# Softmax row sums in a fused attention and sparse FFN block: one add of probability tiles on GpSimd, half the ones-matmuls on TensorE, one VectorE step placed a group later

**Trace summary.** One profiled execution on the slowest core, in us unless ns is written; L12 is line 12 of the kernel. 1 busy time (PEld: TensorE's weight loads), 2 busy tenths in 40 slices (PEclk: granted clock), 3 DMA queues, 4 the chain that ended last, 5 costly groups with the idle time before them and its releaser, 6 DMA issues.

```text
span 158.0 us, 2929 instructions; the slowest of 8 cores (156.9 to 158.6 us)
## 1 busy us (share of the span) xinstructions
PE 152.6 (97%) x1213; PEld 119.9 (76%) x1213; DVE 114.9 (73%) x164; ACT 83.3 (53%) x112; POOL 42.0 (27%) x38
## 2 busy tenths in 40 slices
PE   7999999999999999999999999999999999999993
PEld 2357876876767676656566888999899999988892
DVE  0675557998982769778777488897897989689522
ACT  1567966565476996687501298736583530430200
POOL 5237836699999910000001100000000000000000
PEclk9999999999999999999999999999999999999999
DMA  4899999800196002960029930591520000000003
GB/s 95 209 256 376 357 271 302 274 8 0 38 247 250 2 4 56 245 232 6 4 46 324 290 137 0 141 314 80 159 111 0 0 0 4 0 2 0 0 0 133
DMA packets 6076, 19.65 MB, mean 124 GB/s; under 512 B 816, under 2 KB 1072, under 8 KB 5808
## 3 DMA queue, kind: packets, MB, share of 16 engines
q1 hardware_dynamic: 5440, 18.48, 38.0%
q10 hardware_dynamic: 624, 0.99, 2.6%
HBM read 18.95 MB, written 0.52 MB: 123 GB/s over the span
## 4 chain that ended last, share of the span: by engine, by line
PE 87%; DVE 8%; ACT 2%; issue 1%; POOL 0%; POOLq 0%
PE quad L621 8%; PE last L490 8%; DVE neg_max L968 6%; PE bank L445 4%; PE quad L625 4%; PE bank L297 4%; PE bank L298 3%; PE quad L426 3%; PE bank L299 3%; PE quad L376 2%; PE quad L604 2%; PE last L604 2%; PE bank L604 2%; PE last L602 2%; PE bank L602 2%; PE bank L601 2%
## 5 line engine op out<-in xcount | busy, mean ns | idle before, releaser
L968 DVE TENSOR_REDUCE neg_max<-quad 128x4 f32<-128x2048 f32 x8 | 18.4, 2294 | 2.8 <-PE quad L376 2.7
L735 ACT ACTIVATE gu_hi<-gu_raw 128x1024 fp32r<-128x1024 f32 x16 | 16.3, 1051 | 0.0
L490 PE MATMUL last<-warm 128*128 128x512 bf16 x45 | 13.4, 450 | 1.0 <-POOL warm L661 1.0
L702 POOL TENSOR_TENSOR gu_lo<-gu_raw,gu_hi 128x1024 fp32r<-128x1024 f32 x6 | 14.2, 2398 | 0.0
L674 POOL TENSOR_TENSOR rstd<-var_eps,neg_half 128x1 f32<-128x1 f32 x6 | 3.6, 594 | 36.4 <-DVE var_eps L937 36.4
L678 POOL TENSOR_TENSOR wqk_lo<-wqk_raw,wqk_hi 128x512 fp32r<-128x512 f32 x8 | 11.2, 1417 | 6.5 <-ACT wqk_hi L735 4.7
L985 DVE TENSOR_TENSOR gu_lo<-gu_raw,gu_hi 128x1024 fp32r<-128x1024 f32 x10 | 11.9, 1219 | 0.5 <-ACT gu_hi L735 0.5
L799 ACT ACTIVATE probs<-quad 128x1024 f32<-128x1024 f32 x11 | 10.9, 1022 | 2.3 <-PE quad L430 1.7
L621 PE MATMUL quad<-dn_lo,hT_hi 128*128 128x512 f32 x28 | 10.9, 390 | 0.0
L621 PE MATMUL quad<-dn_hi,hT_hi 128*128 128x512 f32 x28 | 10.9, 390 | 0.0
L888 ACT ACTIVATE h_abs<-h 128x512 f32<-128x512 f32 x6 | 3.8, 632 | 12.9 <-DVE h L1125 12.9
(11 more groups left out here) (211 smaller groups left out, 443.0 us busy)
## 6 DMA issues: line engine op xcount, KB each, us to landing
gu_raw<-w_gu_in SPq DMA_DIRECT2D x16, 512.0 KB, 8.4
dn_raw<-w_down_in SPq DMA_DIRECT2D x8, 512.0 KB, 7.3
wqk_raw<-w_qk_in SPq DMA_DIRECT2D x3, 512.0 KB, 12.1
wv_raw<-w_v_in SPq DMA_DIRECT2D x1, 1024.0 KB, 15.3
wo_raw<-w_o_in SPq DMA_DIRECT2D x1, 1024.0 KB, 22.4
y<-x_in SPq DMA_DIRECT2D x2, 256.0 KB, 5.2
x_other<-x_in ACTq DMA_DIRECT2D x2, 256.0 KB, 5.9
wqk_raw<-w_qk_in SPq DMA_DIRECT2D x2, 256.0 KB, 9.8
```

Of the source, the lines that this page charges most:

```text
L490: nc.tensor.matmul(bank[:], warm[:], warm[:].unsqueeze(1).to_broadcast([P, 4, P]), start=True, stop=True)
L702: nc.gpsimd.tensor_tensor(piece(WLO, s, p), piece(RAW, s, p), piece(WHI, s, p).bitcast(F32), ALU.subtract).then_inc(lo_done[s, *p], 1)
L735: return nc.scalar.activation(dst, src, ACT.Copy)
L968: nc.vector.tensor_reduce(neg_max[:, g, t, 0:P:HD], quad[:], AX.X, ALU.max, negate=True)\
```

**Timings so far.**

| what | us |
| --- | --- |
| median of 3 runs | 160.6 (160.36 to 160.76) |
| profiled execution, its own time | 160.62 |
| span of the cores in it | 156.9 to 158.6 |
| TensorE matmul busy, core with span 158.0 | 152.6 (97%) |
| VectorE busy | 114.9 (73%) |
| ScalarE busy | 83.3 (53%) |
| GpSimd busy | 42.0 (27%) |

**Task.**

```python
q, k, v = (_split(lora_linear(x, W, b, Bm, Am)) for each of q, k, v)   # 16 heads of 32, 512 tokens
scores = jnp.einsum('bhqd,bhkd->bhqk', q, k) * SCALE
attn = jax.nn.softmax(scores, axis=-1)
out = jnp.einsum('bhqk,bhkd->bhqd', attn, v)
...
return lora_linear(out, Wo, bo, Bo, Ao)
```

**Patch.** GpSimd gets a loop over the first three groups: it waits for both `add_probs` of the group and adds the second tile of `p_sum` to the first, in place. `sums` runs once for a group, on that one tile, with the odd batch, behind the new semaphore `folded`. `oT_lo_part(g - 1)`, which stood behind `normalise_o(g - 1)`, now stands one group later, between the two `add_probs` calls (group 0), and behind the last `p_fold` (group 1).

```diff
-            def sums(g, i):
-                if i == 0:
-                    pe.wait_ge(added, 2 * (g + 1))
+            def sums(g):
+                pe.wait_ge(folded, g + 1)
                 for j in range(GH):
                     mm = nc.tensor.matmul(ps_o[g % 2][j * HD:(j + 1) * HD, Q:2 * Q], ones[:, 0:HD],
-                                          p_sum[g % 2][:, j, i * Q:(i + 1) * Q], start=i == 0, stop=i == KH - 1)
-                if i == KH - 1:
-                    mm.then_inc(sum_ready, 1)
+                                          p_sum[g % 2][:, j, 0:Q], start=True, stop=True)
+                mm.then_inc(sum_ready, 1)
...
                 weigh(b - 1)
-                sums(b // 2 - 1, b % 2)
+                if b % 2:
+                    sums(b // 2 - 1)
...
             for p in GU_PIECES[0:2]:
                 lo_part(1, p)
+            for g in range(G - 1):
+                pool.wait_ge(added, 2 * (g + 1))
+                nc.gpsimd.tensor_tensor(p_sum[g % 2][:, :, 0:Q], p_sum[g % 2][:, :, 0:Q], p_sum[g % 2][:, :, Q:KH * Q], ALU.add)\
+                    .then_inc(folded, 1)
...
             for g in range(G - 1):
                 add_probs(g, 0)
+                if g >= 2:
+                    oT_lo_part(g - 2)
                 add_probs(g, 1)
                 if g:
                     normalise_o(g - 1)
-                    oT_lo_part(g - 1)
                 else:
                     weight_o_lo(1)
                     for p in GU_PIECES[2:]:
...
                 .then_inc(added, 1)
+            oT_lo_part(G - 3)
             normalise_o(G - 2)
             normalise_o(G - 1)
```

More of the change, by code:

```diff
@@ L194, in block_kernel @@
         s_ready, exp_done, pv_done = sem("s_ready"), sem("exp_done"), sem("pv_done")
-        added = sem("added")
+        added, folded = sem("added"), sem("folded")
         sum_ready, sum_kept, recip_col_done, recip_done = (sem("sum_ready"), sem("sum_kept"), sem("recip_col_done"),
```

**Estimate beforehand.** Between 60 and 79 us the chain of waits was taken to lie almost wholly on TensorE. 1.4 us lost and some waits more, less 0.5 gained, made about 1.1 us later: 161.6 us, range 159.9 to 162.6.

**Outcome.** The edit cost 0.59% of the run time.

The changed kernel takes 161.57 us (median of 6 runs) where the kernel before took 160.64 us beside it: a ratio of 1.0059, 95% interval 1.0037 to 1.0081. It is slower by 0.9 us. In the profiled execution the cores' spans are 158.7 to 159.8 us (156.9 to 158.6 before).

A forecast was written before the change was run, and what follows sets the result against it.

The forecast's parts named there:

- GpSimd's add and VectorE's splits exclude each other: VectorE's `wo_lo` and `gu_lo` splits: operations with two SBUF inputs block each other across engines; a GpSimd add takes 2.36 us.
- The next adds end 1.4 us later: VectorE's next `p_sum` add ends about 1.4 us later (2.36 - 0.96); its normalisation and ScalarE's rounding `oT_hi` follow.
- The second add of GpSimd ends near 71 us, and TensorE waits for it with its one sum of that group: Second group: GpSimd's add ends 2.4 us behind VectorE's, near 71 us; TensorE would want its `sums` near 69.5.
- The third group inherits the delay through the last batch's exponentials: Third group: the delay passes on through batch 7's exponentials; no separate size given.
- Half of the sums gone: 0.5 us gained: TensorE, 60 to 79 us: three of six `sums` go, about 1.4 us at most; 0.5 us gained, as scores await exponentials.
- The moved low part costs nothing: The output's low part, moved one group later: the forecast gave it no term and no size.
- The sum: 1.4 us lost and 0.5 gained make the end 1.1 us later, 161.6 us: To the last row sums: 1.4 lost and some waits more, less 0.5 gained; TensorE carries 1.1 us to the end.
- The time of 159.9 us for adds and splits that do not block each other: Other side: second fold ends near 69.5 us, nothing slips, 159.9 us; chance 0.2 for faster by over 0.3%.

**Why the prediction was right in its time and not in all of its steps.**

The main cause of the slower time is GpSimd's first add, for group 0. It reads SBUF while VectorE splits two weight pieces that it reads from SBUF too, and the splits took 4.54 us instead of 2.35. With only that one add taken back (group 0 summed as before) the kernel took 160.13 us instead of 161.57, 1.4 us less; with all three adds replaced by memsets of about the same length, which read nothing, it took 160.15.

The time of a run holds more than the spans of its cores, and that rest differs between the kernels. The medians, in us, with the longest span of each run:

| kernel | runs | time | longest span | time less longest span |
| --- | --- | --- | --- | --- |
| before, beside the experiments | 28 | 160.56 | 158.2 | 2.4 (1.8 to 2.95) |
| changed (the 175.87 us not counted) | 5 | 161.55 | 159.8 | 1.8 |
| group 0 summed as before | 10 | 160.13 | 158.35 | 1.8 |
| memsets in place of the adds, row sums left out | 10 | 160.15 | 158.1 | 2.1 |
| low part back behind each normalisation, all adds kept | 10 | 161.07 | 159.3 | 1.8 |
| no add on GpSimd, one sum of a constant tile, row sums left out | 8 | 159.80 | 158.0 | 1.8 |

So in the spans the change cost about 1.6 us, and some 0.6 us of that came back outside them. No run shows what that rest is. The cost of the first add, taken back alone, is 1.4 to 1.5 us either way (161.57 less 160.13 in the times, 159.8 less 158.35 in the spans).

- *GpSimd's add and VectorE's splits exclude each other.* Right. The forecast had it from one split that took 2.29 us beside GpSimd and 1.22 alone. The Trainium skill says so too ("SBUF — State Buffer", section "Who interferes with whom"): a VectorE instruction with two SBUF inputs contends with a GpSimd instruction that reads SBUF, not with one that only writes it. The traces agree with both halves: 4.54 us beside the add, 2.35 beside the memsets.
- *The next adds end 1.4 us later.* Right in kind, mis-sized: they began 1.15 us later against the first add (7.87 us behind it instead of 6.72). The splits grew by 2.19 us, not by the 2.36 of a whole GpSimd add, and the 0.96 us of idle time took the first part of it. ScalarE's wait for the first normalisation grew by 1.4 us (0.46 to 1.85).
- *The second add of GpSimd ends near 71 us, and TensorE waits for it with its one sum of that group.* This step failed. That add ended at 70.63 us, but no sum stood idle for it. TensorE had already stood 1.60 us before the matmuls by v ahead of that sum: they begin to fill a bank that the first normalisation must have read, and that normalisation was late. The wait was in the program (`o_normed` in `weigh`); the forecast did not follow it. Without that stall those matmuls would have begun at 68.3 us and the sum about 1 us behind them, 1.3 us ahead of the add's end (an estimate from these rows): a wait of nearly the same size stood behind the one that came first, so by this estimate the missed wait changed the time by little.
- *The third group inherits the delay through the last batch's exponentials.* The three cores that kept their clock show another way: there TensorE stood a further 0.77 us ahead of the matmuls by v of the last group's first batch, for the second normalisation.
- *Half of the sums gone: 0.5 us gained.* Mis-sized. With the matmuls halved, the low part moved and no add on GpSimd, the time was 159.80 us against 160.58, 0.8 us less, but the longest span only 0.2 us less (158.0 against 158.2), and the stretch from VectorE's first add to the last row sums 20.20 us against a median of 20.29. What was not gained went into waits for normalisations (0.21 and 0.67 us on the core read), not only into the wait for exponentials that the forecast named.
- *The moved low part costs nothing.* The forecast gave it no term. Put back alone, it brought 161.07 us, 0.5 less than the change. On cores that kept their clock the stretch became 0.4 us shorter (21.18 against 21.58), since between the third group's two adds the low part delays the second of them, and so the next normalisation. On cores whose clock fell it stayed at 22.3 us, and fewer cores fell: 29 of 80 over the ten runs, 21 of 40 over the changed kernel's five. The three of the ten in which four or five fell took 161.37 to 161.68 us, no less than the change. How the 0.5 us divides between the move and the clock is open.
- *The clock.* Not in the forecast. In the profiled execution five of eight cores fell to 1.2 GHz behind the stall of 1.6 us, and their stretch to the last row sums is 0.7 us longer than that of the three that did not (22.3 against 21.6). The five had reached this stage sooner, though (VectorE's first add at 56.90 to 57.99 us, against 58.23 to 58.33), so they span 158.7 to 159.8 us and the three 159.2 to 159.4. In the five runs the slowest core that kept its clock spans 0 to 0.7 us less than the slowest of all, 0.3 in the mean: an estimate of what the clock adds to the longest span. Where the waits there were 0.8 us or less (group 0 summed as before, memsets, no add), no core of 28 runs fell: the lowest clock was 0.998.
- *The sum: 1.4 us lost and 0.5 gained make the end 1.1 us later, 161.6 us.* Loosely added: 1.4 less 0.5 is 0.9, the further waits that brought it to 1.1 have no price of their own, and 160.6 with 1.1 is 161.7. The time of 159.9 us for adds and splits that do not block each other has no working either: a gain of 0.5 gives 160.1, and with the memsets, where nothing blocks, the kernel took 160.15.

So the total of 161.6 us met 161.57 with a main mechanism that was right, and by luck in the sum: the spans grew by 1.6 us and not by 1.1, and the kernel got some 0.6 us back outside them, which no term of the forecast held. The moved low part and the clock were not in it either, and the delay was carried by another wait than the one named.

Open: what the time outside the spans is, and why the kernel before has more of it; and why the same stall dropped the clock on some cores only. One core of the kernel before, the one with the longest span, showed an idle of 0.64 us in this stage that no engine released; the other kernels' cores show at most 0.42 us of that sort. Its cause is not known.

**What to carry to other kernels.**

Before giving GpSimd work that reads SBUF, list what VectorE runs in that window: here, of a GpSimd add and a VectorE instruction with two SBUF inputs, the one that came second stood until the other ended (the add 0.95 us, the split 2.19), and a row with such a pair anywhere in the trace gives the price. Then follow the delay through every semaphore that waits for that VectorE stream, the release of PSUM banks included, since the first to bite was not the result of the moved work. Work taken off TensorE is worth only what the next wait leaves: here the stage became 0.1 us shorter for 1.3 to 1.4 us of matmuls. And set the cores' spans beside the times: here what a time holds beyond the longest span differs by 0.6 us between the kernels, as much as some of the effects.

**What the runs showed of the hardware that was not expected.**

- VectorE did not keep its advantage across back-to-back instructions: the add that waited for `wo_lo` went ahead when that ended, before the `gu_lo` split that was next (the add ended at 63.72 us, 2.2 us after `wo_lo` did, and that split took 3.40 us instead of about 1.2).
- Behind a stall of 1.57 to 1.61 us, the same on all eight cores, the granted clock fell from 2.4 to 1.2 GHz on five of them and not on three.
- The same clash showed no wait on TensorE where VectorE had room: with group 0 summed as before, GpSimd's third add stretched `p_fold` from 1.22 to 2.07 us, and the stage's stretch was 20.41 to 20.46 us on every core, inside the 20.12 to 20.95 of the kernel before.
